# A transformer block on eight cores: mask and key path in halves, a new order of the steps, 128-row scores

**Profile.** One profiled execution on the slowest core, in us unless ns is written; L12 is line 12 of the kernel. 1 busy time (PEld: TensorE's weight loads), 2 busy tenths in 40 slices (PEclk: granted clock), 3 DMA queues, 4 the chain that ended last, 5 costly groups with the idle time before them and its releaser, 6 DMA issues.

```text
span 56.5 us, 1466 instructions; the slowest of 8 cores (55.3 to 56.5 us)
## 1 busy us (share of the span) xinstructions
PE 47.9 (85%) x543; PEld 34.3 (61%) x543; DVE 39.0 (69%) x125; ACT 29.5 (52%) x69; POOL 25.0 (44%) x55
## 2 busy tenths in 40 slices
PE   4999679897999999799999999999999794956300
PEld 2338559553644677465889999999998541603000
DVE  2823579898997095762495877589977966699850
ACT  0841568863299469706799775407297405304000
POOL 5955560039988895808152820000390033047400
PEclk9999999999999999999999999999999999999965
DMA  0494899998000000000000000000000000000011
GB/s 0 126 277 77 218 265 302 342 325 309 28 12 0 0 0 0 0 0 12 0 12 0 6 6 0 0 12 0 0 6 0 0 0 0 0 0 0 0 46 46
DMA packets 1591, 3.42 MB, mean 61 GB/s; under 512 B 176, under 2 KB 1200, under 8 KB 1328
## 3 DMA queue, kind: packets, MB, share of 16 engines
q1 hardware_dynamic: 1296, 3.05, 18.7%
q10 hardware_dynamic: 288, 0.28, 1.5%
HBM read 3.20 MB, written 0.13 MB: 59 GB/s over the span
## 4 chain that ended last, share of the span: by engine, by line
PE 63%; DVE 17%; DMA 9%; issue 4%; ACT 2%; SPq 1%; DVEq 0%
PE ps L1093 11%; PE ps L1029 9%; DMA mask_sb<-mask 9%; PE ps L963 5%; PE ps L960 3%; PE ps L1075 3%; PE ps L997 3%; PE ps L1077 3%; PE ps L920 3%; PE ps L1076 3%; DVE acc L784 3%; PE ps L1002 2%; PE ps L1130 2%; DVE inv_sum L734 2%; DVE xq_t L847 2%
## 5 line engine op out<-in xcount | busy, mean ns | idle before, releaser
L364 POOL TENSOR_TENSOR rstd<-var_e,half_neg 128x1 f32<-128x1 f32 (+1 forms) x7 | 4.1, 582 | 17.3 <-DVE var_e L647 17.3
L1152 PE MATMUL ps<-const-float32-0.0 128*128 128x512 bf16 x24 | 7.9, 473 | 0.8 <-PEq L1227 0.8
L1093 PE MATMUL ps<-w_sb,h_sb 128*128 128x128 f32 x64 | 8.4, 279 | 0.0
L551 ACT ACTIVATE probs<-ps 128x512 f32<-128x512 f32 x10 | 5.6, 596 | 5.1 <-PE ps L1002 5.1
L1093 PEld LDWEIGHTS ps<-w_sb,h_sb 128*128 128x128 f32 x64 | 7.6, 192 | 0.2 <-issue 0.2
L712 DVE TENSOR_REDUCE neg_max<-ps 128x4 f16<-128x616 f32 x8 | 6.3, 803 | 1.0 <-PE ps L963 0.8
L784 DVE SCALAR_TENSOR_TENSOR acc<-ps,wx,acc 128x128 f32<-128x128 f32 x14 | 4.9, 351 | 1.4 <-PE ps L1093 0.9
L576 ACT ACTIVATE h_sb<-ps 128x512 f32<-128x512 f32 x8 | 4.6, 589 | 2.2 <-PE ps L1077 2.1
L1075 PE MATMUL ps<-xn_hi,w_hi 128*128 128x128 f16 x32 | 5.7, 219 | 0.0
L1077 PE MATMUL ps<-xn_hi,w_lo 128*128 128x128 f16 x32 | 5.7, 219 | 0.0
L1076 PE MATMUL ps<-xn_lo,w_hi 128*128 128x128 f16 x32 | 5.7, 219 | 0.0
(11 more groups left out here) (193 smaller groups left out, 110.8 us busy)
## 6 DMA issues: line engine op xcount, KB each, us to landing
w_sb<-w SPq DMA_DIRECT2D x2, 1024.0 KB, 10.6
rest_sb<-w_rest SPq DMA_DIRECT2D x1, 263.5 KB, 6.1
ctxw_sb<-w_ctx SPq DMA_DIRECT2D x1, 193.0 KB, 5.5
mask_sb<-mask SPq DMA_DIRECT2D x1, 154.0 KB, 4.9
ctx_wk_sb<-ctx_wk ACTq DMA_DIRECT2D x1, 148.5 KB, 3.2
x_sb<-x SPq DMA_DIRECT2D x1, 128.0 KB, 3.0
first_sb<-w_first ACTq DMA_DIRECT2D x1, 128.0 KB, 5.1
out<-x SPq DMA_DIRECT2D x2, 64.0 KB, 1.6
```

Of the source, the lines that this page charges most:

```text
L551: nc.scalar.activation(probs[:, s, u, :], bank(SCB + n % 2), ACT.Exp).then_inc(probs_ready, 1)
L1093: last = nc.tensor.matmul(down_place(s, e), h_sb[:, s, 2 * e + c, :], w2_sb[:, 2 * e + c, :], start=(c == 0), stop=(c == 1))
L1152: nc.tensor.matmul(bank(idle), zero.broadcast_to([P, P]), zero.broadcast_to([P, 4 * P]), start=True, stop=True)
```

**Old kernel.**

| what | value |
|---|---|
| time, median of 3 runs | 58.32 us (58.22 to 58.34) |
| profiled execution: time, span of its slowest core | 58.3 us, 56.5 us |
| busy share: TensorE, VectorE, ScalarE, GpSimd | 85%, 69%, 52%, 44% |
| chain that ended last: TensorE, VectorE, transfers | 63%, 17%, 9% |
| mask on that chain | 8.8% (issued 1.16 us, 4.95 us) |
| a row of scores on that chain | pair L960 0.24 us, pair L963 0.37 us |

**Reference program.**

```python
# x (4,512,128), ctx (4,154,128), mask (4,512,154); 16 heads of 8
x = x + tanh(g_xattn[0]) * xattn0(layernorm(x), ctx, mask)   # q, k, v, masked softmax, Wu, bu
x = x + tanh(g_ffn[0])   * moe(layernorm(x))                 # 8 experts of 256, top 2, silu
x = x + tanh(g_xattn[1]) * xattn1(layernorm(x), ctx)         # K_hat = cos((ctx@Wk+bk)@Wr + br)
x = x + tanh(g_ffn[1])   * fp8_ffn(layernorm(x))             # bf16, rounded to e4m3

# xattn0
scores = where(mask == 0, -1e9, einsum(q, k)); out = softmax(scores) @ v @ Wu + bu
```

**Modification.** The mask comes in two transfers, one for each tile, and is reduced, scaled and turned into a bias by tile. The values' weights `wv0` travel with the context's weights. The key path runs in two halves of two groups, each with a PSUM bank of its own; of its eight block copies four go to GpSimd, one to ScalarE and three to VectorE, where before there were four of double width (three on VectorE, one on ScalarE). GpSimd makes the two narrow identities. The row scores contract 128 rows where they contracted 64. The lists have a new order up to the first exponentials and in the tail.

```diff
-FIRST_COLS, FIRST_N = columns([("wq0", P), ("wv0", P)])
-CTX_COLS, CTX_N = columns([("wk1", P), ("wr1", P), ("wv1", P), ("bk1", 1), ("br1", 1)])
+CTX_COLS, CTX_N = columns([("wk1", P), ("wv0", P), ("wr1", P), ("wv1", P), ("bk1", 1), ("br1", 1)])
...
+        def key_place(i):
+            return ps[:, ROWB + 2 * i, :].rearrange("p (b t) -> p b t", b=2)[:, :, 0:T]
...
             "tensor": listed("""
-                warm:7:9 kx xn0_t vx xn0_t:1 q q:0:1 q:1 row kc row:0:1 z cen max row:0:2 row:0:3 sc sc:0:1 row:1
-                av max:0:1 row:1:1 ...
-                ... warm:7:6 xq:1 y1 warm:7:4 y1:1
+                warm:7:8 kx kx:1 xn0_t q q:0:1 kc row row:0:1 vx row:0:2 xn0_t:1 q:1 z max row:0:3 cen sc sc:0:1
+                row:1 av max:0:1 row:1:1 ...
+                ... warm:7:6 y1 xq:1 warm:7:4 y1:1
             "vector": listed("""
-                norm0 mask rq xn0 xn0:1 k_rows k_dve k_dve:0:1 q k_dve:0:2 vr q:0:1 row row:0:1 q:1 max row:0:2
-                scales row:0:3 row:1 ...
-                ... norm3 p1_r:1 xn3 p1_t:1 o1:1 norm3:1 peak xq xn3:1 peak:1 xq:1 x4 ys:1 yb:1 x4:1
+                norm0 mask rq xn0 k_rows k_dve k_dve:0:1 mask:1 rq:1 q xn0:1 k_rows:1 q:0:1 k_dve:1:0 row vr
+                row:0:1 max row:0:2 q:1 row:0:3 scales row:1 ...
+                ... norm3 p1_r:1 xn3 peak p1_t:1 o1:1 norm3:1 xq xn3:1 peak:1 xq:1 x4 ys:1 yb:1 x4:1
             "scalar": listed("""
-                wk wq idents kx xn0_t xn0_t:1 vhi q k_act:0:3 q:0:1 q:1 kc gates z cen sc ... xu xq xq:1 ys
+                wk wq kx xn0_t kx:1 q q:0:1 k_act:1:1 kc xn0_t:1 gates vhi q:1 z cen sc ... xu xq ys xq:1
             "gpsimd": listed("""
-                ident norm0 centre bias x_bu sums bias:1 ... norm3 norm3:1 xq xq:1 yb
+                ident idents norm0 bias k_pool:0:2 k_pool:0:3 k_pool:1:2 k_pool:1:3 centre x_bu sums bias:1 ...
+                ... norm3 xq norm3:1 yb xq:1
...
-            sp.dma_start(mask_sb[:, :, :].rearrange("p s t -> p (s t)"), mask[:, :]).then_inc(mask_in, 16)
+            sp.dma_start(mask_sb[:, 0, :], mask[:, 0:T]).then_inc(mask_in[0], 16)
             sp.dma_start(ctxw_sb[:, :], w_ctx[:, :]).then_inc(ctxw_in, 16)
+            sp.dma_start(mask_sb[:, 1, :], mask[:, T:2 * T]).then_inc(mask_in[1], 16)
             sp.dma_start(rest_sb[:, :], w_rest[:, :]).then_inc(rest_in, 16)
...
+            def key_blocks(i, j):      # gpsimd
+                pool.wait_ge(k_st_set, i + 1)
...
+                r, g = slice(ROWS * j, ROWS * j + ROWS), slice(2 * i, 2 * i + 2)
+                nc.gpsimd.tensor_copy(kdiag[r, g, j, :], k_st[r, g, :]).then_inc(k_block_set, 1)
...
             def row_scores(s, g):
                 if s == 0 and g == 0:
-                    pe.wait_ge(k_ready, HG)
+                    pe.wait_ge(k_ready, 2)
+                    pe.wait_ge(k_block_set, 2)
                     pe.wait_ge(idents_set, 1)
+                if s == 0 and g == 1:
+                    pe.wait_ge(k_st_set, 2)
+                if s == 0 and g == 2:
+                    pe.wait_ge(k_ready, 3)
+                    pe.wait_ge(k_act_set, 1)
+                    pe.wait_ge(k_block_set, 4)
                 if g >= 2:
                     pe.wait_ge(max_done[s], g - 1)
...
-                half = P // 2
                 for i in range(2):
-                    r = slice(half * i, half * i + half)
-                    nc.tensor.matmul(o[:, 2 * i:2 * i + 2, :], qst[r, s, g, :], kdiag[r, g, 2 * i:2 * i + 2, :],
+                    nc.tensor.matmul(o[:, 2 * i:2 * i + 2, :], qst[:, s, g, :], kdiag[:, g, 2 * i:2 * i + 2, :],
                                      start=True, stop=False)
```

More of the change, by code:

```diff
@@ L86, in flamingo_half @@
         ident = sb("ident", [P, P], F32)
-        first_sb = sb("first_sb", [P, FIRST_N], F32)
+        first_sb = sb("first_sb", [P, P], F32)
         ctxw_sb = sb("ctxw_sb", [P, CTX_N], F32)
@@ L201, in named @@
             return lambda name: t[:, cols[name][0]:cols[name][1]]
-        w_a, w_c, w_r, cst = (named(FIRST_COLS, first_sb), named(CTX_COLS, ctxw_sb), named(REST_COLS, rest_sb),
-                              named(CONST_COLS, c_sb))
+        w_c, w_r, cst = named(CTX_COLS, ctxw_sb), named(REST_COLS, rest_sb), named(CONST_COLS, c_sb)
         ps = stack.enter_context(nc.psum_tensor("ps", [P, 8, 512], F32))
@@ L248, in in_blocks @@
                 "p g (j c) -> p g j c", c=ROWS)[:, :, :, 0:DK]
-        (x_in, mask_in, first_in, ctx_in, ctxw_in, rest_in, w1_in, w2_in, kern_in, stored) = sems(
-            "x_in mask_in first_in ctx_in ctxw_in rest_in w1_in w2_in kern_in stored")
-        half_set, peak_ready = sem("half_set"), sem("peak_ready")
+        (x_in, first_in, ctx_in, ctxw_in, rest_in, w1_in, w2_in, kern_in, stored) = sems(
+            "x_in first_in ctx_in ctxw_in rest_in w1_in w2_in kern_in stored")
+        half_set, k_block_set, k_act_set = sems("half_set k_block_set k_act_set")
+        mask_in, kept_set = tile_sems("mask_in kept_set")
         kern_v_set, kern_r_set, kern_q_set = sems("kern_v_set kern_r_set kern_q_set")
@@ L294, in flamingo_half @@
-                o1:1 xq warm:7:6 xq:1 y1 warm:7:4 y1:1
+                warm:7:8 kx kx:1 xn0_t q q:0:1 kc row row:0:1 vx row:0:2 xn0_t:1 q:1 z max row:0:3 cen sc sc:0:1
+                row:1 av max:0:1 row:1:1 row:1:2 sc:0:2 av:0:1 row:1:3 max:1 sc:0:3 sc:0:4 av:0:2 av:0:3 av:0:4
+                sc:1 sc:1:1 max:1:1 proj av:1 sc:1:2 sc:1:3 av:1:1 sc:1:4 xn1_t av:1:2 av:1:3 av:1:4 up up:0:1 wqk
+                proj:1 gate v1 up:0:2 down up:0:3 xn1_t:1 down:0:1 gate:1 up:1 down:0:2 down:0:3 up:1:1 up:1:2 x2_t
@@ L295, in flamingo_half @@
+                down:1 s1 up:1:3 down:1:1 down:1:2 down:1:3 p1_t x2_t:1 o1 s1:1 warm:7:4 p1_t:1 warm:7:1 o1:1 xq
+                warm:7:6 y1 xq:1 warm:7:4 y1:1
                 """),
             "vector": listed("""
-                norm0 mask rq xn0 xn0:1 k_rows k_dve k_dve:0:1 q k_dve:0:2 vr q:0:1 row row:0:1 q:1 max row:0:2
-                scales row:0:3 row:1 max:0:1 row:1:1 max:1 row:1:2 row:1:3 attn max:1:1 proj norm1 xn1 xn1_t
-                w_fp8 attn:1 proj:1 norm1:1 gate xn1:1 pick xn1_t:1 down down:0:1 down:0:2 gate:1 down:0:3 pick:1
@@ L300, in flamingo_half @@
-                norm2 down:1 s1 down:1:1 down:1:2 down:1:3 norm2:1 p1_t o1 s1:1 norm3 p1_r:1 xn3 p1_t:1 o1:1
-                norm3:1 peak xq xn3:1 peak:1 xq:1 x4 ys:1 yb:1 x4:1
+                norm0 mask rq xn0 k_rows k_dve k_dve:0:1 mask:1 rq:1 q xn0:1 k_rows:1 q:0:1 k_dve:1:0 row vr
+                row:0:1 max row:0:2 q:1 row:0:3 scales row:1 max:0:1 row:1:1 max:1 row:1:2 row:1:3 attn max:1:1
+                proj norm1 xn1 xn1_t w_fp8 attn:1 proj:1 norm1:1 gate xn1:1 pick xn1_t:1 down down:0:1 down:0:2
@@ L302, in flamingo_half @@
+                gate:1 down:0:3 pick:1 norm2 down:1 s1 down:1:1 down:1:2 down:1:3 norm2:1 p1_t o1 s1:1 norm3 p1_r:1
+                xn3 peak p1_t:1 o1:1 norm3:1 xq xn3:1 peak:1 xq:1 x4 ys:1 yb:1 x4:1
                 """),
             "scalar": listed("""
-                wk wq idents kx xn0_t xn0_t:1 vhi q k_act:0:3 q:0:1 q:1 kc gates z cen sc sc:0:1 w_up w_up:0:1
-                sc:0:2 sc:0:3 sc:0:4 w_up:0:2 sc:1 sc:1:1 sc:1:2 sc:1:3 xn1_t sc:1:4 khat w_up:0:3 up up:0:1 wqk
-                gate v1 up:0:2 xn1_t:1 up:0:3 up:1 gate:1 up:1:1 x2_t up:1:2 up:1:3 s1 p1_t x2_t:1 s1:1 p1_t:1
@@ L307, in flamingo_half @@
-                xu xq xq:1 ys
+                wk wq kx xn0_t kx:1 q q:0:1 k_act:1:1 kc xn0_t:1 gates vhi q:1 z cen sc sc:0:1 w_up w_up:0:1 sc:0:2
+                sc:0:3 sc:0:4 w_up:0:2 sc:1 sc:1:1 sc:1:2 sc:1:3 xn1_t sc:1:4 khat w_up:0:3 up up:0:1 wqk gate v1
+                up:0:2 xn1_t:1 up:0:3 up:1 gate:1 up:1:1 x2_t up:1:2 up:1:3 s1 p1_t x2_t:1 s1:1 p1_t:1 xu xq ys
+                xq:1
                 """),
             "gpsimd": listed("""
-                ident norm0 centre bias x_bu sums bias:1 bias_r zred w_lo w_lo:0:1 w_lo:0:2 norm1 w_gate w_fp8
@@ L311, in flamingo_half @@
-                w_lo:0:3 norm1:1 norm2 v1 norm2:1 norm3 norm3:1 xq xq:1 yb
+                ident idents norm0 bias k_pool:0:2 k_pool:0:3 k_pool:1:2 k_pool:1:3 centre x_bu sums bias:1 bias_r
+                zred w_lo w_lo:0:1 w_lo:0:2 norm1 w_gate w_fp8 w_lo:0:3 norm1:1 norm2 v1 norm2:1 norm3 xq norm3:1
+                yb xq:1
                 """),
@@ L356, in identity, with half_identities @@
                 nc.gpsimd.tensor_scalar(ident[:, :], diag[:, :], 0.0, 1.0, ALU.is_equal, ALU.mult).then_inc(ident_set, 1)
+            def half_identities(*_):
+                pool.wait_ge(ident_set, 1)
+                nc.gpsimd.tensor_copy(identb[:, :], ident[:, :])
+                nc.gpsimd.tensor_copy(ident16[:, :], ident[:, :]).then_inc(idents_set, 1)
+            def key_blocks(i, j):
+                pool.wait_ge(k_st_set, i + 1)
+                pool.wait_ge(kdiag_zero, 1)
+                if i == 0 and j == 2:
+                    pool.wait_ge(bias_ready, 1)
+                else:
```

(72 more changed lines are left out.)

**Outcome.** Run time went up by 2.2%.

The change makes the kernel slower: 59.51 us median of 5 runs (59.28 to 60.37) against 58.32 (57.92 to 59.01), a ratio of 1.0222 (95% interval 1.0174 to 1.027), or 1.2 to 1.3 us.

What follows compares the result with a forecast made beforehand. Where the change acts, the prediction took the kernel to wait for data, then an engine handover, with TensorE nearly full only afterwards. Sum: 1.15 - 0.35 - 0.2 = 0.6 us slower, 58.9 us, within 57.8 to 59.7.

Steps and rivals of the forecast that it cites:

- the main wait: Between first row maximum and turned maxima: the turned maxima wait for z behind the second tile's work, beginning 14.3 instead of 13.15.
- the gain ahead of the first maximum: Up to the first row maximum: with half a mask in front, the first normalized tile can start some 0.9 us sooner.
- The first row maximum ends 1.3 us sooner, near 10.8 instead of 12.1: End of the first row maximum: half mask and halved key path put it near 10.8 us, before near 12.1.
- From there, 3.5 us to the turned maxima instead of 1.0: After the first maximum: third row, second tile's transpose, queries, copies and z take 3.5 us with handovers, before about 1.0.
- About 0.35 us comes back, since one row of scores is done ahead: After the turned maxima: one row of scores already done, less the centring, returns about 0.35 of the 1.15 us.
- The 128-row scores count as nothing: Row scores on TensorE: the second pass takes the time in which the identity's load stood open, so no cost.
- The tail gains 0.2 us: At the end: VectorE's 0.28 us peak moves out from before the last tile's normalization, worth 0.2 us.
- The way named for the other side: Up to the turned maxima: first maximum at 9.5 us, second tile's work in TensorE's idle time, 57.7 us; faster 0.28.

**Why the prediction was wrong in its size.**

**The main cause.** The new order puts the second tile's transpose and queries, and with them the projection z and the rest of the values, between the first row maximum and the turned maxima; that stretch grew from 1.86 to 4.59 us, counted from the beginning of the maximum. Before, TensorE did that work while it waited for the keys, so it cost nothing. With the new order alone, the kernel before took 4 to 6% more (ratio 1.0572, 1.0502 to 1.0641; lowest run 60.63 us against a median of 58.25); with these steps set back ahead in the changed kernel, it came level with the kernel before (0.9956, 0.9914 to 0.9998; median of all runs 58.54 us against 58.25), where the change as made takes 2.2% more.

The prediction said slower by 0.6 us, at 58.9; the kernel became slower by 1.2 to 1.3 us (59.51 us; 1.0222), inside the range that was given and about twice what was forecast. The direction and the main wait were right; two terms of the sum were mis-sized, the gain ahead of the first maximum above all. Point by point:

- *The first row maximum ends 1.3 us sooner, near 10.8 instead of 12.1.* This is the step that failed most. After the change it ends at 10.7 (median of the cores: beginning at 9.91, 0.78 long), near what was said. But the 12.1 was that of the one profiled core, whose mask reduction began only at 6.13 us; on the other seven it began between 4.45 and 5.65 and ended no later than GpSimd's inverse deviation, so there the queries did not wait for the mask. The median core ended its first maximum at 11.5. So the gain was 0.8 us, not 1.3. On the slowest core after the change the maximum ended at 11.71, only 0.4 us sooner than 12.1, for the second half of the mask (last point).
- *From there, 3.5 us to the turned maxima instead of 1.0.* The steps named were right, and so was VectorE's wait for the rest of the values: 2.10 us. The size was 3.8 us, and a step was left out: the values' projection, put ahead of the third row of scores. On a core whose first maximum ended at 11.71 that projection held TensorE to about 12.1, and the third row began at 12.07, 0.36 us after the maximum. From there to the turned maxima at 15.53 it took 3.46 us, about the 3.5 that were counted. With z moved ahead of the second tile's queries, 0.64 us of the stretch went and the ratio fell to 1.0091. The Trainium skill, page "PSUM — Partial Sum Buffer", section "Engine vs sequencer instructions", calls the queues of ScalarE, VectorE and GpSimd strict FIFO. This trace agrees: VectorE stood 2.10 us before the rest of the values with the second row of scores finished at 11.56.
- *About 0.35 us comes back, since one row of scores is done ahead.* The number came out, 0.38 (from 9.10 to 8.72 us), but in part by luck: with the new order alone it was 0.20 (8.90), and with the 64-row scores put back in the changed kernel it was again 8.90, so about half of it goes with the 128-row scores.
- *The 128-row scores count as nothing.* They cost nothing, and gave a little: a row took 0.53 us back to back, against 0.61 with 64 rows, and with the 64-row scores put back the changed kernel got no faster (1.0301, 1.024 to 1.0362), with 0.13 us more from the first maximum to the end of the first tile's attention. As said, the second pass found room ahead of the identity's matmuls (from the row's first matmul to them it was 0.27 us instead of 0.24); what came on top is the load of the next row's weights, from the identity's matmuls to the next row 0.26 us instead of 0.37. The Trainium skill, page "TensorE: Matmul & The Clock Gate", section "Step-by-step: what each phase is for", says that a weight load is pulled ahead of running matmuls if the row groups don't conflict or if it goes to the background buffer. The trace agrees for the 128-row form, where the load of the next row's weights began 0.10 us ahead of its matmuls, under the running pair of the bias; with 64 rows it began only together with them, after 0.25 us without a weight load. Which of the two conditions decides no run here tells.
- *The tail gains 0.2 us.* Right: from the reciprocal at the end of the first tile's attention, the last tile's normalization begins 0.21 us sooner (28.45 instead of 28.66 us) and the last output rows 0.29 sooner (31.62 instead of 31.91).
- *Left out:* the second half of the mask. On the slowest core VectorE waited 1.32 us for it, on three others 0.20 to 0.27. It put that core's first maximum some 0.9 us later than on cores whose first tile was normalized within 0.13 us of it. Queued earlier, the half held no core, and the stretch from the beginning of the first maximum to the turned maxima stayed at 4.60 us; the time was no lower (60.58 us median, lowest 59.48).

With the measured sizes, as medians of the cores, the sum is 1.26 us: the first maximum began 0.80 us sooner (10.71 to 9.91), the way from there to the turned maxima grew by 2.73, and 0.38 and 0.29 came back. The way named for the other side, in which the second tile's work fills idle time of TensorE, did not occur in this order. Turning the maxima before that work gave back little: the stretch from the first maximum to them fell to 2.02 us, but the wait moved behind them (from there to the end of the first tile's attention 8.72 became 10.63 us), and the time stayed at 59.1 us or more. Only with the second tile's queries ahead of the second row of scores did the time come down to that of the kernel before.

**What to carry to other kernels.**

When a list of steps is reordered, ask of each step that moves in which idle time it ran before, and whether the new place has any; a step that was free while an engine waited for data is paid in full behind that wait. Follow each in-order list across the engines until it closes: here VectorE's next maximum hung on a ScalarE copy behind a TensorE transpose behind a row of scores that waited for the maximum before. And before a wait for a transfer enters a sum, read it on all cores: the slowest core's wait was not the others', and with that wait gone the time is set by what holds the next core.

**What the runs showed of the hardware.**

The arrival of the second half of the mask differed by more than a microsecond between the cores of one execution: VectorE took it up at 8.61 us on one core and by 7.48 on the other seven, with the transfer issued at 2.10 in the profiled core's timeline. On that core the chain puts the landing of its 77 KB 6.49 us after the issue, where the whole mask of 154 KB, queued two issues earlier, took 4.95 on the slowest core of the kernel before: the smaller transfer was not the sooner one. What held it on that one core no run tells; queued one issue earlier, it held VectorE on no core. Matmul pairs of 64 rows were shorter than those of 128 (0.30 against 0.43 us), but the row of scores that they belong to was longer (0.61 against 0.53), with the next row's load beginning only together with that row.
